# Whole expert blocks instead of two parts in the last three expert rounds

### Which function is being tuned?

```python
def _gated_mlp(x, w1, w3, w2):
    return jax.nn.silu(x @ w1.T) * (x @ w3.T) @ w2.T
...
    routed, _ = jax.lax.scan(step, jnp.zeros_like(x), (expert_w1, expert_w3, expert_w2, combine.T))
...
x = x + _L0_ffn_ref(_layernorm(x, axis=-1), L0_ffn_wg, L0_ffn_shared_w1, L0_ffn_shared_w3, L0_ffn_shared_w2, L0_ffn_expert_w1, L0_ffn_expert_w3, L0_ffn_expert_w2)
```

### What was edited?

Round 4 still gets its blocks in two parts. Rounds 5, 6 and 7 get each block in one transfer of 1,536 columns (768 KB), issued after the down product of round t - 4. The down products of these rounds no longer wait for a transfer of their own. The order of issues becomes: up part of 4, down part of 4, whole 5, whole 6, whole 7; before it was up 4, up 5, up 6, down 4, down 5, up 7, down 6, down 7.

```diff
+    def load_found_entire(self, sp, dram, t):
+        numbers = self.load_numbers(sp, t)
+        sp.wait_ge(self.k.s("block_y"), 6 + t - 3)
+        self.load_found(sp, dram, t, numbers, 0, EXP, self.UP_LOADED[t][0])
+
     def found_sync(self, sp, dram):
         s = self.k.s
         sp.wait_ge(s("l0_hin"), 4)
         four = self.load_numbers(sp, 4)
         self.load_found_up(sp, dram, 4, four)
-        five = self.load_numbers(sp, 5)
-        self.load_found_up(sp, dram, 5, five)
-        six = self.load_numbers(sp, 6)
-        self.load_found_up(sp, dram, 6, six)
         self.load_found_down(sp, dram, 4, four)
-        seven = self.load_numbers(sp, 7)
-        self.load_found_down(sp, dram, 5, five)
-        self.load_found_up(sp, dram, 7, seven)
-        self.load_found_down(sp, dram, 6, six)
-        self.load_found_down(sp, dram, 7, seven)
+        for t in range(5, ROUNDS):
+            self.load_found_entire(sp, dram, t)
...
-    DOWN_LOADED = {4: ("block_in2", 128), 5: ("quant_in", 80), 6: ("x_const_in", 96), 7: ("block_in0", 208)}
+    DOWN_LOADED = {4: ("block_in2", 128)}
...
-        if t >= 4:
+        if t in self.DOWN_LOADED:
             sem, count = self.DOWN_LOADED[t]
             pe.wait_ge(s(sem), count)
```

### Where does the old version spend its time?

How to read it: one execution, slowest core, us unless ns; L and a number is a source line. 1 busy time by engine, 2 the same in 40 slices (tenths; PEclk the granted TensorE clock), 3 DMA queues, 4 the chain that set the end, 5 groups by cost and what they waited for, 6 DMA issues and landing times.

```text
span 1075.7 us, 23419 instructions
## 1 busy us (share of the span) xinstructions
PE 1003.9 (93%) x9600; PEld 797.7 (74%) x9600; DVE 707.2 (66%) x1352; ACT 500.3 (47%) x889; POOL 239.5 (22%) x361
## 2 busy tenths in 40 slices
PE   8999899797999989999989899999999999999886
PEld 3755675365676557776765789999999999999764
DVE  3746357485785568888546686776666576776467
ACT  3242222364676268888665533433333233331475
POOL 4731517020231000000012421210010133332030
PEclk9999999998999999999999999999999999999999
DMA  9761979757654234000131000131111122100000
GB/s 377 316 242 73 327 268 359 285 164 185 164 145 158 84 137 155 1 2 2 51 147 40 1 1 21 41 118 40 44 56 40 53 67 70 60 21 11 2 2 11
DMA packets 42202, 116.66 MB, mean 108 GB/s; under 512 B 4592, under 2 KB 13296, under 8 KB 40432
## 3 DMA queue, kind: packets, MB, share of 16 engines
q1 hardware_dynamic: 38192, 103.56, 28.4%
q0 software_dynamic: 2752, 9.44, 2.5%
q10 hardware_dynamic: 1152, 2.16, 0.5%
HBM read 99.94 MB, written 15.20 MB: 107 GB/s over the span
## 4 chain that ended last, share of the span: by engine, by line
PE 65%; DVE 11%; issue 3%; ACT 2%; SPq 2%; DMA 1%; POOL 1%; ACTq 0%; POOLq 0%; DVEq 0%
PE ps L2598 11%; PE ps L2555 10%; PE ps L1740 6%; PE ps L2112 6%; PE ps L2453 4%; PE ps L2442 4%; PE ps L1900 3%; PE ps L2103 3%; PE ps L1911 3%; PE ps L433 2%; PE ps L1748 1%; DMA arena<-experts_in 1%; SPq L554 1%; PE ps L2462 1%; DVE arena L2749 1%
## 5 line engine op out<-in xcount | busy, mean ns | idle before, releaser
L2598 PE MATMUL ps<-arena 128*128 128x129 f32 x1024 | 126.6, 276 | 1.7 <-DVE xn L2785 1.7
L2598 PEld LDWEIGHTS ps<-arena 128*128 128x128 f32 x1024 | 119.6, 191 | 2.5 <-ACT arena L2704 2.1
L2038 DVE TENSOR_REDUCE st<-ps 128x1 f32<-128x512 f32 x128 | 82.5, 686 | 27.5 <-PE ps L1900 25.7
L2737 DVE TENSOR_REDUCE probT<-ps 128x128 f32<-128x1024 f32 x64 | 82.6, 1290 | 22.0 <-PE ps L2555 12.9
L2215 DVE CUSTOM_DVE_ANT_0 arena<-ps,arena 128x1024 f32<-128x1024 f32 x64 | 75.8, 1222 | 21.7 <-PE ps L2103 18.4
L2704 ACT ACTIVATE arena<-arena 128x1024 f32<-128x1024 f32 x64 | 71.1, 1111 | 27.4 <-DVE arena L2749 27.4
L2677 ACT COPY w<-ps 128x128 f32<-128x128 f32 x32 | 8.5, 265 | 160.1 <-PE ps L2564 160.1
L1985 ACT ACTIVATE arena<-ps 128x1024 f32<-128x1024 f32 x64 | 65.7, 1029 | 36.0 <-PE ps L1911 35.0
L2749 DVE TENSOR_TENSOR arena<-ps,probT 128x1024 f32<-128x1024 f32 x64 | 79.6, 1286 | 1.1
L2112 PEld LDWEIGHTS ps<-const,arena 128*128 128x128 f32 x512 | 54.8, 141 | 31.5 <-issue 24.3
L170 POOL TENSOR_SCALAR small<-small 128x4 f32<-128x4 f32 (+1 forms) x44 | 13.3, 303 | 285.6 <-DVE small L2492 152.8
(11 more groups left out here) (515 smaller groups left out, 2017.7 us busy)
## 6 DMA issues: line engine op xcount, KB each, us to landing
arena<-ctxT_in SPq DMA_DIRECT2D x28, 512.0 KB, 4.1
arena<-experts_in SPq DMA_DIRECT2D x15, 768.0 KB, 6.1
arena<-experts_in SPq DMA_DIRECT2D x15, 512.0 KB, 8.6
key_parts<-w POOLq DMA_DIRECT2D x16, 384.0 KB, 6.6
arena<-key_parts SPq DMA_DIRECT2D x32, 192.0 KB, 3.3
arena<-blocks_in SPq DMA_DIRECT2D x6, 768.0 KB, 19.7
arena<-ctx_in SPq DMA_DIRECT2D x2, 2176.0 KB, 25.1
arena<-early_values SPq DMA_DIRECT2D x4, 1088.0 KB, 11.9
```

The lines of the kernel that those rows point to most:

```text
L2038: dve.tensor_reduce(self.mx[:, u % 2, n:n + 1], k.ps[:, n % 2, :], AX.X, ALU.max).then_inc(s("reduced"), 1)
L2598: last = pe.matmul(k.ps[:, 7, 0:DH + 1], self.prob(u)[:, ch * P:ch * P + P], v, start=(ch == 0), stop=(ch == MC))
L2737: dve.tensor_reduce(self.largest[:, h * P:(h + 1) * P], bank.rearrange("p (c t) -> p t c", t=P), AX.X, ALU.max).then_inc(s("c3_max"), 1)
```

### What were the times without the change?

| what | value |
|---|---|
| median of 3 runs | 1075.42 us (1073.46 to 1076.70) |
| the profiled execution's own time | 1077.47 us |
| its span in the trace | 1075.7 us |
| granted clock, mean | 0.988 |
| PE busy | 1003.9 us (93%) |
| DVE busy / ACT busy | 707.2 us / 500.3 us |
| found blocks' transfers (L554) | 15 of 512 KB, 15 of 256 KB |
| first and last issue of them | 163.7 us, 189.9 us |

### What was expected?

Transfers, not TensorE, were taken to bound the expert rounds. Round 7's blocks landing 4.8 us later, less 0.8 us back from the clock, gave 4.0 us more: 1079.4 us, between 1076.4 and 1083.0.

### What happened to the run time?

Change in run time: +0.62%.

| | before | with the change |
|---|---|---|
| median | 1076.06 us (6 runs, 1071.43 to 1079.27) | 1084.04 us (6 runs, 1076.05 to 1087.28) |
| ratio to before | | 1.0062, 95% interval 1.0035 to 1.0088 |
| profiled execution, its own time / span | 1077.47 / 1075.7 us | 1087.28 / 1085.5 us |
| found blocks' transfers | 15 of 512 KB, 15 of 256 KB | 4 of 512 KB, 4 of 256 KB, 11 of 768 KB |
| round 0's up product starts | 160.56 us | 161.98 us |

A forecast was written before the change was run, and what follows sets the result against it.

The forecast's parts named there:

- The transfers bound the kernel here, not TensorE: Expert rounds: round 7's up product had waited 4.28 us for blocks, with DMA engines full at 394 to 416 GB/s.
- More bytes stand ahead of round 7: Down parts of rounds 6 and 7, formerly behind round 7's up parts, now come in turn within whole blocks.
- Eleven blocks and two writes, 9.4 MB, flow at 405 GB/s from 2 us after the wait on: Rounds 5 to 7: after the wait ends near 176.1 us, bytes take 23.3 us, landing about 201.4, 4.8 us later.
- The long gap now lies ahead of round 6, and 0.8 us come back from the clock: Last rounds: part of the slow-clock stretch passes while round 7 is still loading, returning 0.8 us.
- The way to no slowdown: Rounds 5 to 7: 430 GB/s lands round 7 near 200.1 us; full clock returns about 2 us; kernel about 1076.9 us.

### Why the prediction had the direction right and the loss too small

**The main cause.** The expert rounds wait for their found blocks, and whole blocks make round 7's arrive later in two ways, both measured. They put 1.84 MB of down columns ahead of round 7's up columns; done alone in the kernel before, that delayed round 7 by 4.5 us (ratio 1.0042). And they hold the transfers of rounds 5 to 7 until the down product of four rounds before is done, where its up product had been enough; the late waits alone, in the kernel before, delayed round 7 by 5.4 us (ratio 1.0059). Of these it is round 5's that counts: with it in two parts under its old waits, and rounds 6 and 7 still whole and late, round 7 was 4.8 us later than before, near the 4.5 of the bytes. Together, in the changed kernel, the delay was 7.6 us in the traces (round 7 at 43.7 us after round 0 instead of 36.1), and the kernel took 6.7 us more (3.8 to 9.5). Taking either cause out of the changed kernel returned about 3 us at round 7: with round 5 in two parts as before, round 7 came at 40.9 us and the ratio was 1.0012 (0.9987 to 1.0037); with all up columns ahead of the down columns it came at 40.5 us and the ratio was 1.0038 (1.0018 to 1.0058). The two overlap, so they don't add up, and these two intervals overlap as well, so the runs don't rank them.

**"The transfers bound the kernel here, not TensorE": right.** PE's waits for found blocks went from 4.3 to 10.7 us in the traces, while its busy time stayed at 1004 us. The delay passed whole to the next layer: its first scores stood 7.6 us later too.

**"More bytes stand ahead of round 7": right, and of the right size.** The bytes up to round 7 went from 13.4 to 15.1 MB (the length of the stretch times its rate). The Trainium skill's DMA: Bandwidth & Descriptors gives, under "Where 436 GB/s comes from", a fabric ceiling of 435 GB/s, and says that for loads from HBM a limit of about 358 GB/s binds. The trace agrees with the first, its fullest windows of 2 us being at 427 to 430 GB/s, and not with the second, for this program on one core: it held 404 GB/s over the last 18 us ahead of round 7 before the change. The measurement decides.

**"Eleven blocks and two writes, 9.4 MB, flow at 405 GB/s from 2 us after the wait on": this step failed.** The prediction put round 7 4.8 us later; it was 7.6. The 2 us were right, but by luck. Round 1's down product ended at 177.56 us and round 5's first bytes moved at 179.50. Half of that time SyncE was still reading the numbers of the found blocks, so that the first issue was at 178.53; the 2 us had been worked out from landing times alone. What failed is the time for round 5's blocks. They were to take 8.7 us (3.54 MB with one of the writes, at 405 GB/s) and took 12.8, so that round 5 started 30.3 us after round 0 and not 26.4. The windows of the changed kernel, from the first bytes to round 5's last landing, and from there to round 7's (length, busy per engine, then clock, DMA share and GB/s):

```profile
179.50:192.26 12.76, 5.03 (x48) 2.84 (x46) 6.22 (x13) 1.84 (x5) 7.78 (x9) 0.86 1.00 376
192.26:205.65 13.39, 10.47 (x84) 4.83 (x84) 3.69 (x10) 2.55 (x7) 0.00 (x0) 0.88 1.00 392
```

In the first of them the DMA moved 4.8 MB (12.76 us at 376 GB/s), and only 3.15 MB were round 5's: 0.74 MB of round 6's blocks, both writes (0.79 MB) and 0.1 MB of round 4's rest got through ahead of round 5's last column. I had summed the bytes as if all sixteen DMA engines ended each block together. They don't: fifteen of the sixteen landing signals of round 5's last block were in by 190.8 us, the last at 192.3. So of the 4.0 us lost, 3.1 are the 1.26 MB more (at 405 GB/s) and 0.9 the lower rate, which fell to 315 GB/s at 182 to 184 us although the engines were busy throughout; why, no run shows. About 1 us comes back, as the second write was already through. The rest stayed: from round 5's last landing on, the seven blocks left took 13.4 us, no more than the 13.6 us that 405 GB/s would give.

**"The long gap now lies ahead of round 6, and 0.8 us come back from the clock": wrong in this trace.** The long gap lay ahead of round 5 (7.8 us; 1.0 us ahead of round 6). The granted clock fell to 0.50 during the 7.8 us wait ahead of round 5, and again at 206 to 208 us after the 2 us wait ahead of round 7. From round 7's start to the next layer's first scores it took 16.69 us before and 16.67 us after. Where round 7 ran at full clock, that stretch took 15.0 us: with round 5 put back, with two transfers for each block, with all up columns first, and with round 3's down product moved ahead. So a clock that comes back is worth 1.7 us, more than I said, and as one trace of each kernel is all there is, and the changed kernel's is its slowest execution, it may have come back in others of its executions.

**The sum.** I predicted 4.0 us more, the measured ratio says 6.7. The time for the bytes was 2.8 us too short at round 7, and the 0.8 us from the clock did not come; with them 4.0 becomes the 7.6 us that the traces show, which lies within the interval of 3.8 to 9.5 us. (The traces are 9.8 us apart, since 1.4 us lie ahead of round 0 and 0.8 us behind the next layer's first scores, where the change does nothing.) The median of 1084.04 us is 1 us above the range given; the ratio applied to the median that the prediction started from gives 1082.1 us (1.0062 x 1075.42), inside it. The way to no slowdown that I named, larger transfers at about 430 GB/s, isn't there: the rate from round 5's first bytes to round 7's landing was 376 and then 392 GB/s, and with each whole block split again into 1,024 and 512 columns under the same wait, the ratio was 1.0074 (1.0046 to 1.0103), no different from the change itself.

### What carries over to other kernels?

When transfers bound a stretch, joining two into one has a price in time even if the bytes and the rate stay the same: the joined one starts at the later of the two releases, and its second half goes ahead of whatever the next consumer needs first. Ask of every transfer what stands ahead of the columns awaited next, and whether the DMA engines have a backlog at the moment when its wait ends. Where they had none, an earlier release gained time, but less than its length: round 5's first transfer issued 9.1 us sooner brought round 7 2.8 us sooner. Where they had one, an earlier issue gained nothing: with round 3's down product moved ahead, round 7's last transfer was issued 9.1 us sooner and landed no sooner. And a sum of bytes over the mean rate gives the landing too early, because transfers from further behind get through first on the engines that are ahead; here that was most of a miss of 2.8 us.

### What did the runs show of the hardware?

- The sixteen DMA engines of a core don't end a transfer together. With round 3's down product moved ahead in the changed kernel, round 7's transfers were issued 9.1 us sooner (counted from round 0), while round 5's were still landing, and the last took 17.7 us to land where 7.8 us had done: fifteen of its sixteen signals were in by 204.3 us, the last at 206.2, and the DMA moved 252 and 209 GB/s in 202 to 206 us, its engines 62% and 84% busy. The Trainium skill's DMA: Bandwidth & Descriptors says under "Queues, rings and completion order" that a copy is split over up to 16 engines, each with its own ring, and that completion isn't in order over the issuing engine. The traces agree with both: sixteen signals for each block, and in the kernel before a transfer issued at 184.68 us landed at 196.19, ahead of one issued at 184.16 that landed at 196.59.
- The same up product of 16 matmuls took 1.92 us at full clock and 3.46 to 3.64 us where the granted clock was 0.50 for nearly all of it, after waits for its blocks of 3.3 us (the kernel before with late waits) to 7.8 us (the changed kernel).
- Reading four block numbers on SyncE took 3.4 us between two groups of issues: the changed kernel read from 174.96 us to 178.39, though round 1's down product was done at 177.56.
